# First expert product with the weights stationary, row tiles in a fixed order, eight weight subtractions moved

**Profiler page.** The page is one execution under the profiler, slowest core; times in us unless marked ns, Lnnn a source line. Parts: engine busy times, 40 slices in busy tenths (PEclk is TensorE's granted clock), DMA queues, the critical chain, the costliest instruction groups (busy, mean ns, idle before and its releaser), DMA issues. The chain is left out here.

```text
span 208.3 us, 4285 instructions
## 1 busy us (share of the span) xinstructions
PE 171.4 (82%) x1168; PEld 133.8 (64%) x1169; DVE 132.9 (64%) x365; ACT 112.7 (54%) x284; POOL 76.1 (37%) x125
## 2 busy tenths in 40 slices
PE   6799799974998889999731867999999999999700
PEld 6689678652886679878521834776667766777400
DVE  0216956789877866787878815357866678666730
ACT  2366555693778677768650016555665546655200
POOL 4381243447044112211310430234445544464440
PEclk9999999999699999999985589999999999999965
DMA  4999996798025866771600010001100111001100
GB/s 137 314 296 362 298 226 158 245 355 323 25 74 176 256 189 254 268 271 49 204 27 0 4 46 25 28 0 55 33 25 25 37 50 32 28 19 35 50 5 14
DMA packets 17005, 26.13 MB, mean 125 GB/s; under 512 B 1738, under 2 KB 13284, under 8 KB 16992
## 3 DMA queue, kind: packets, MB, share of 16 engines
q1 hardware_dynamic: 14848, 22.74, 35.1%
q0 software_dynamic: 1472, 2.71, 4.7%
q10 hardware_dynamic: 672, 0.52, 0.8%
HBM read 24.12 MB, written 2.37 MB: 127 GB/s over the span
## 5 line engine op out<-in xcount | busy, mean ns | idle before, releaser
L438 ACT ACTIVATE work<-bank 128x224 f32<-128x224 f32 (+3 forms) x66 | 30.1, 457 | 35.6 <-PE bank L904 14.3
L647 DVE TENSOR_TENSOR w_all<-w_all 128x1024 bf16<-128x1024 f32 x32 | 38.1, 1218 | 0.0
L574 ACT ACTIVATE work<-bank,b1T 128x128 f32<-128x128 f32 x88 | 26.4, 373 | 17.9 <-PE bank L1128 17.9
L438 ACT ACTIVATE w_all<-w_all 128x1024 f16<-128x1024 f32 x32 | 33.2, 1051 | 0.0
L323 POOL TENSOR_TENSOR st<-st 112x1 f32<-112x1 f32 (+1 forms) x27 | 10.8, 401 | 53.5 <-DVE st L627 53.5
L839 DVE CAST work<-work 128x256 f16<-128x256 f32 x44 | 13.5, 307 | 19.2 <-ACT work L574 19.2
L389 POOL DMA_INDIRECT work<-x_rows,idx_in x13 | 15.1, 1160 | 26.1 <-DVE idx_in L818 10.3
L1139 PE MATMUL bank<-w_all,work 128*128 x88 | 24.0, 273 | 0.3 <-DVE work L841 0.2
L1140 PE MATMUL bank<-w_all,work 128*128 x88 | 24.0, 273 | 0.0
L1141 PE MATMUL bank<-w_all,work 128*128 x88 | 24.0, 273 | 0.0
L892 PE MATMUL bank<-work 128*112 128x112 f32 (+2 forms) x72 | 16.4, 352 | 5.4 <-DVE work L799 3.5
(11 more groups left out here) (168 smaller groups left out, 335.8 us busy)
## 6 DMA issues: line engine op xcount, KB each, us to landing
w_all<-in_L_ffn_w SPq DMA_DIRECT2D x32, 512.0 KB, 9.7
work<-in_ctx SPq DMA_DIRECT2D x8, 375.0 KB
x_rows<-x SPq DMA_DIRECT2D x8, 112.0 KB, 2.5
work<-in_x SPq DMA_DIRECT2D x1, 448.0 KB, 10.2
work<-in_x SPq DMA_DIRECT2D x1, 336.0 KB, 5.9
wqk_s<-in_L_attn_W_qk ACTq DMA_DIRECT2D x1, 256.0 KB, 3.9
w_all<-in_L_xattn_Wq SPq DMA_DIRECT2D x1, 256.0 KB, 6.0
w_all<-in_L_attn_W_v ACTq DMA_DIRECT2D x1, 256.0 KB, 6.8
```

The source lines that it names most:

```text
L438: return act.activation(dst, src, ACT.Copy, scale=scale)
L574: last = act.activation(hid[:, c * P:(c + 1) * P], bank[2 + h][:, k * P:(k + 1) * P], ACT.Relu, bias=b1T[:, bass.ds(e * FC + c, 1)])
L647: dve.tensor_tensor(low(i // 4, i % 4, 0, QW), raw(i, 0, QW), high(i // 4, i % 4, 0, QW), ALU.subtract).then_inc(s["lo_ready"], 1)
```

**Timings so far.**

| what | value |
|---|---|
| time before, median of 3 runs | 214.64 us (210.52 to 214.76) |
| profiled execution, its own time | 210.05 us |
| span of that profile | 208.3 us |
| PE busy | 171.4 us, 82% |
| DVE busy | 132.9 us, 64% |
| ACT busy | 112.7 us, 54% |
| POOL busy | 76.1 us, 37% |
| PE in the chain that ended last | 32% |
| last routing step on DVE ends, first tile's rows on PE | 116.7 us, 120.79 us |
| last scatter issued | 202.40 us |

**Reference program.**

```python
# 8 sequences of 112 rows (896 rows of 256 numbers), 8 experts, 1024 hidden units, f32
x = layernorm(x + causal_attention(x))               # first attention
x = layernorm(x + cross_attention(ctx, ctx, x))      # second attention, 375 context rows
top_idx = argmax(x @ gate_w.T + gate_b + expert_bias)  # one expert for each row
for e in range(8):
    mask = top_idx == e
    h = relu(x @ w1[e] + b1[e])                      # 256 -> 1024, the first product
    y = h @ w2[e] + b2[e]                            # 1024 -> 256, the second product
    out = out + mask * y
x = layernorm(x + out)
```

**Patch.** Before, the rows were the stationary side of the first product, four times three products of 512 columns a tile. Now 128 x 128 blocks of the weights are stationary and the 128 rows of the tile move, 48 products a tile; the result has the hidden units on the partitions, and the transposes and the copies ahead of them are gone. Tiles 0 to 7 are the first tile of each expert, at addresses known when the kernel is built. Tiles 8 to 10 are always computed too; an expert's further rows lie there, and SyncE copies the first weights of these tiles (1 MB each) to fixed places in SBUF. Tiles from 11 on stand under conditions. Rows are gathered into a ring of six buffers. Six subtractions leave the attention stages for tiles 0 to 5 (one each); with the two that already stood behind the routing, eight are there.

```diff
-        HIGH_SECOND = [3, 2, 3, 2, 2, 2, 2, 2, 4]
+        HIGH_MIDDLE = [1, 1, 1, 1, 1, 1, 0, 0, 0]
+        HIGH_LATE = [1, 0, 1, 0, 0, 0, 0, 0, 0]
         LOW_FIRST = [0, 0, 1, 1, 1, 1, 1, 2, 1]
-        LOW_EARLY = [0, 2, 1, 1, 0, 0, 2, 1, 1]
-        LOW_LATE = [4, 0, 2, 1, 2, 2, 0, 1, 0, 2]
+        LOW_EARLY = [0, 2, 1, 1, 0, 0, 1, 1, 0]
+        LOW_LATE = [4, 0, 2, 1, 2, 1, 0, 0, 0]
...
+        def first_weights(i, at, n, part):
+
+            if i < E:
+                return part(i, 0, at, n), part(i, 1, at, n)
+            k = i - E
+            e, q = (E, 0) if k == 0 else (E, 2) if k == 1 else (0, 0)
+            return part(e, q, at, n), part(e, q + 1, at, n)
...
+            sp.wait_ge(s["used_ready"], 2)
+            sp.wait_ge(s["lo_ready"], QUARTERS)
+            for k in range(ALWAYS - E):
+                e = sp.value_load(spill_expert[0:1, k:k + 1], min_val=0, max_val=E - 1)
+                if k == 2:
+                    sp.wait_ge(s["h1_psum"], 1)
+                    for copied in spill_in[:2]:
+                        sp.wait_ge(copied, 16)
+                to = (0 if k == 2 else 4 * E + 2 * k) * QW
+                sp.dma_start(w_all[:, to:to + 2 * QW], w_all[:, bass.ds(e * 4 * QW, 2 * QW)]).then_inc(spill_in[k], 16)
...
+            def gather(i):
+
+                pool.indirect_dma_start(xg[i % RING], None, x2_rows, bass.IndirectOffsetOnAxis(ap=row_in[:, i:i + 1].bitcast(U32), axis=0),
+                                        bounds_check=last_row, oob_is_err=False).then_inc(gathered[i % RING], 16)
+
+            def scatter(i):
+
+                pool.wait_ge(s["o_ready"], i + 1)
                 waited(pool)
                 pool.indirect_dma_start(out.rearrange("b s d -> (b s) d"),
-                                        bass.IndirectOffsetOnAxis(ap=idx_out[u][:, :].bitcast(U32), axis=0),
-                                        y3n[u], None, bounds_check=last_row, oob_is_err=False).then_inc(scattered[u], 16)
+                                        bass.IndirectOffsetOnAxis(ap=row_out[:, i:i + 1].bitcast(U32), axis=0),
+                                        y3n[i % 2], None, bounds_check=last_row, oob_is_err=False).then_inc(scattered[i % 2], 16)
...
+            for i in range(RING):
+                gather(i)
             pool.wait_ge(s["used_ready"], 2)
-            used = pool.value_load(slots_used[0:1, 0:1], min_val=TILES, max_val=SLOTS)
+            used = pool.value_load(tiles_used[0:1, 0:1], min_val=E, max_val=COLS)
+            pool.wait_ge(s["rows_out_ready"], 1)
+            for i in range(ALWAYS):
+                rstd(3, i, P)
+                if i + RING < ALWAYS:
+
+                    pool.wait_ge(s["y3_ready"], i + 1)
+                    gather(i + RING)
+                scatter(i)
...
+            split_hi(3)
...
+            def relu_half(i, e, h):
+
+                act.wait_ge(s[f"h{h}_psum"], i + 1)
+                for k in range(FC // 2):
+                    c = h * FC // 2 + k
+                    if k % 2 == 0 and i:
+                        act.wait_ge(s[f"lo{c // 2}_ready"], i)
+                    bias = b1T[:, e * FC + c:e * FC + c + 1] if isinstance(e, int) else b1T[:, bass.ds(e * FC + c, 1)]
+                    last = act.activation(hid[:, c * P:(c + 1) * P], bank[h][:, k * P:(k + 1) * P], ACT.Relu, bias=bias)
+                    if k % 2 == 1:
+                        last.then_inc(s[f"h{c // 2}_ready"], 1)
...
-                        for h in range(2):
-                            act.wait_ge(s[f"pre{h}_psum"], n + 1)
-                            copy(pre[:, h * FH:(h + 1) * FH], bank[h][:, :]).then_inc(s[f"pre{h}_ready"], 1)
-                        for h in range(2):
-                            act.wait_ge(s[f"hT{h}_psum"], n + 1)
-                            for k in range(FC // 2):
-                                c = h * FC // 2 + k
-                                last = act.activation(hid[:, c * P:(c + 1) * P], bank[2 + h][:, k * P:(k + 1) * P], ACT.Relu,
-                                                      bias=b1T[:, bass.ds(e * FC + c, 1)])
-                                if k % 2 == 1:
-                                    last.then_inc(s[f"h{c // 2}_ready"], 1)
-                                if c == 1:
-                                    rows_hi(n + 1, 1 - u)
...
+            rows_hi(0)
+            split_hi(2)
+            for i in range(ALWAYS):
+                e = i if i < E else spill[i - E]
+                relu_half(i, e, 0)
+                if i + 1 < ALWAYS:
+                    rows_hi(i + 1)
+                relu_half(i, e, 1)
+                if i in (1, 2):
+                    split_hi(1)
...
-            split_lo(LOW_LATE[B + 1])
...
+            split_lo(2)
...
+            def residual(i):
+
+                if i:
+                    dve.wait_ge(s["o_ready"], i)
+                else:
+                    dve.wait_ge(s["rows_out_ready"], 1)
+                dve.wait_ge(s["y3_psum"], i + 1)
+                dve.tensor_tensor(y3, bank[4 + i % 2][:, 0:D], xg[i % RING], ALU.add).then_inc(s["y3_ready"], 1)
+                ln_mean(3, y3, P, i)
+                ln_merge(3, P, i)
...
+            rows_lo(0)
+            for i in range(ALWAYS):
+                if i >= 2:
+                    residual(i - 2)
+                split_hidden(i, 0)
+                if i >= 2:
+                    finish_rows(i - 2)
+                split_hidden(i, 1)
+                if i + 1 < ALWAYS:
+                    rows_lo(i + 1)
+                split_hidden(i, 2)
+                split_hidden(i, 3)
+                if i < 6:
+                    split_lo(1)
+            for i in range(ALWAYS - 2, ALWAYS):
+                residual(i)
+                finish_rows(i)
...
+            def first_product(i, h, weights):
+
+                if i:
+                    pe.wait_ge(s[f"h{2 * h + 1}_ready"], i)
+                x_hi, x_lo = xgT_hi[i % 2], xgT_lo[i % 2]
+                for k in range(FC // 2):
+                    at = (h * FC // 2 + k) * P
+                    dst = bank[h][:, k * P:(k + 1) * P]
+                    his, los = weights(at, high), weights(at, low)
+                    for d in range(DC):
+                        pe.matmul(dst, his[d], x_hi[:, d, :], start=(d == 0), stop=False)
+                        pe.matmul(dst, his[d], x_lo[:, d, :], start=False, stop=False)
+                        last = pe.matmul(dst, los[d], x_hi[:, d, :], start=False, stop=(d == DC - 1))
+                last.then_inc(s[f"h{h}_psum"], 1)
+
+            def second_product(i, e):
+
+                if i >= 2:
+                    pe.wait_ge(s["y3_ready"], i - 1)
+                dst = bank[4 + i % 2][:, 0:D]
+                for c in range(FC):
+                    if c % (FC // 4) == 0:
+
+                        pe.wait_ge(s[f"lo{c * 4 // FC}_ready"], i + 1)
+                    q, at = DC + c * D // QW, c * D % QW
+                    hi, lo = (w[:, c * P:(c + 1) * P] for w in (hid_hi[i % 2], hid_lo[i % 2]))
+                    pe.matmul(dst, hi, high(e, q, at, D), start=(c == 0), stop=False)
+                    pe.matmul(dst, lo, high(e, q, at, D), start=False, stop=False)
...
-            def first_product(e, u, h):
-
-                for d in range(DC):
-                    pe.matmul(bank[h][:, :], xgT_hi[u][:, d, :], high(e, d, h * FH, FH), start=(d == 0), stop=False)
-                    pe.matmul(bank[h][:, :], xgT_lo[u][:, d, :], high(e, d, h * FH, FH), start=False, stop=False)
-                    last = pe.matmul(bank[h][:, :], xgT_hi[u][:, d, :], low(e, d, h * FH, FH), start=False, stop=(d == DC - 1))
-                last.then_inc(s[f"pre{h}_psum"], 1)
-
-            def flip_hidden(n, h):
-                pe.wait_ge(s[f"pre{h}_ready"], n + 1)
-                for k in range(FC // 2):
-                    c = h * FC // 2 + k
-                    last = pe.transpose(bank[2 + h][:, k * P:(k + 1) * P], pre[:, c * P:(c + 1) * P], ident[:, :])
-                last.then_inc(s[f"hT{h}_psum"], 1)
...
-            def slot(t, u, e, e_before):
-
-                n = 2 * t + u
-                pe.wait_ge(s["xgT_lo_ready"], n + 1)
...
+            flip_rows(0)
+            for i in range(ALWAYS):
+                pe.wait_ge(s["xgT_lo_ready"], i + 1)
+                if i < E:
+                    pe.wait_ge(s["lo_ready"], 4 * i + 2)
+                else:
+                    pe.wait_ge(spill_in[i - E], 16)
                 for h in range(2):
-                    first_product(e, u, h)
-                if e_before is not None:
-                    pe.wait_ge(s["y3_ready"], n)
-                for h in range(2):
-                    if e_before is not None:
-                        second_product(e_before, 1 - u, n - 1, range(h * FC // 2, (h + 1) * FC // 2))
-                    flip_hidden(n, h)
-                    if h == 0:
-                        flip_rows(1 - u, t + u)
-                        if u == 1:
```

(155 more changed lines are left out.)

144 lines of the change are left out of this document (30 added, 114 removed).

**Estimate beforehand.** TensorE bounds the tiles, VectorE next at 5.8 us each. Savings of 7.5 (tiles), 1 (first tile), 3 (ahead of routing) and 1 us (drain) take 210.05 to 197.5 us, set to 199 us for the median; range 193 to 206 us.

**Effect.** The edit saved 7.2% of the run time.

| | median | lowest to highest |
|---|---|---|
| before | 213.02 us (4 runs) | 210.52 to 214.76 |
| changed | 195.67 us (4 runs) | 194.94 to 196.69 |

The ratio is 0.9279, with a 95% interval of 0.9197 to 0.936: the changed kernel is faster by about 7%. Medians in this document are over all runs of a kernel; ratios leave out runs in a slower state (here those over 1.5% above the kernel's fastest), so a ratio can differ from the quotient of two medians. The profiled execution took 194.94 us, with a span of 193.1 us beside 208.3 us.

The account below looks back on a forecast made before the run.

Parts of the forecast that it names:

- TensorE bounds the tiles, and the weight loads of 48 short products stay hidden: Tiles: TensorE never idle in 6.55 us; eight transposes (0.87 us) go, 48 products cost 2.65 us, about 5.7 us a tile.
- The fear that a pair would cost 0.11 us: First product: weight load plus 128-column product 0.11 us, so 5.3 us, tile 8.3 us, kernel about 226 us; chance of slower 0.06.
- 5.8 us a tile, set by VectorE's busy time plus a subtraction: Tiles: VectorE's 4.6 us plus a 1.2 us subtraction in tiles 0 to 5; 0.75 us saved times ten, 7.5 us.
- 3 us ahead of the router by moved subtractions: Late attention steps ahead of the routing: subtractions of 1.21 us each leave VectorE there, counted as 3 us saved.
- The first tile gains 1 us: First tile: loses its copy and transposes ahead of the next row split, 1 us saved.
- one tile's share of 0.75 us: Each of ten tiles: saving per tile at 5.8 us a tile, 7.5 us in all.
- The drain, the end behind the last tile, gains 1 us: End of the last tile: two blocks of transposes and a copy go, 1 us saved.
- Set 1.5 us on top for the median: Whole kernel: 197.5 us raised to 199 us, as the median before lay 4.6 us above the profiled run.
- The sum, 197.5 us: Whole kernel: all savings, 12.5 us, off the profiled 210.05 us.

**Why the prediction was right, and where its steps were off.**

The forecast was 199 us, in a range of 193 to 206 us; the kernel took 195.67 us. The main cause of the gain is the direction of the first product. With the rows made stationary again and everything else of the change kept, the kernel took 209.8 us in place of 197.6 us on the same chip, where the kernel before took 211.4 us; its three lowest runs were still 9.5 us above the changed kernel. TensorE's time is two thirds of it: with eight idle transposes a tile, which nobody waits for, the stretch from the first rows to the end grew by 8.1 us (a slow clock of 1.6 us in the first tile taken off), and with the old product by 11.9 us. Of the last 3.8 us, 2.5 us lie at both ends of the tile stage and go, as the traces have it, with the chain of copy out, transpose and relu; 1.3 us lie in the running tiles, where in the kernel with the old product TensorE waits 0.36 us between two tiles for VectorE's split of the rows.

Step by step:

- *TensorE bounds the tiles, and the weight loads of 48 short products stay hidden*: right. The first product takes 2.68 us against 2.60 us before, 0.056 us for each product, and a tile falls from 6.55 to 5.63 us where nothing else binds. The reading behind it was sound: eight loads with short products in 0.32 us, at most 0.04 us each. The fear that a pair would cost 0.11 us, as a transpose does, was wrong. That TensorE is never idle in a tile was not quite so: between a tile's bias and the next first product 0.24 us passed before, 0.11 us now. Those 0.13 us a tile are the part of the 0.92 us that the forecast did not have.
- *5.8 us a tile, set by VectorE's busy time plus a subtraction*: the average over eight tiles is 5.81 us (46.48 us), but that is luck, for two errors cancel. Tiles without a bound VectorE take 5.63 us; three tiles take 5.99 to 6.17 us, because VectorE's turn holds 0.5 us of waiting for GpSimd besides its work, which a busy sum leaves out. With the six moved subtractions left out all of these tiles took 5.63 us, 1.4 us less in all.
- *3 us ahead of the router by moved subtractions*: mis-sized. It measured 2.26 us from the last row maximum to the router, and 2.23 us by putting the subtractions back. Of this, 1.6 us lie ahead of TensorE's transposes (the flip) of the last rows for the router and 0.7 us behind them, where two subtractions of 2.35 us ran up to the router's first operation. The forecast missed that TensorE's clock stood beside them: at 1.2 GHz its gate products ended only 0.13 us earlier, so the whole 0.7 us comes only when the clock stays up as well. In three kernels with the subtractions moved it did not, and the stretch took 10.2 us in place of 9.84 us. The forecast also did not net the move: the tiles give 1.4 us back, and with the subtractions put back the kernel took 197.9 us beside 197.6 us. The move is worth about 1 us by the profiles and nothing that the times can tell.
- *The first tile gains 1 us*: it sized only the copy and the transposes ahead of the next split. With one tile's share of 0.75 us the sum held 1.75 us up to the end of tile 0's second product; it measured 2.31 us.
- *The drain, the end behind the last tile, gains 1 us*: too small. With the share of one more tile the sum held 1.75 us from the bias of tile 8 to the end; it measured 3.98 us. The old product alone is 3.1 us of it (1.65 us as idle transposes, the rest as the chain), and 0.9 us belong to the rest of the change, as with the old product and all else kept the end was 0.9 us shorter than before.
- *Set 1.5 us on top for the median*: wrong step. The sum, 197.5 us, was already high, since the stretches gave 15.2 us in all and not 12.5 us; the spread of the first median did not carry over, and the changed kernel's median, 195.67 us, lies 0.7 us from its profiled execution.

The fixed order, constant addresses and ring of six, a large part of the diff, brought 0.3 us net in the tile stage when the product was turned back: 1.2 us gained at the two ends, 0.9 us lost in the running tiles to the later split of the rows. In the changed kernel the 0.13 us from one tile to the next may be theirs too; no run has the new direction without them.

**What to carry to other kernels.**

Where a product's result must be transposed for the next product, choose the operand that stays stationary so that it comes out transposed; here 48 products of 128 columns cost TensorE 2.68 us against 2.60 us for 12 of 512, and the transposes, 0.87 us a tile, and their chain at both ends were free to win. Moving work out of one stage is to be netted against the stage that takes it: 2.2 us gained, 1.4 us given back, by the turn of an engine with its waits (6.16 us) and not by its busy sum. Compare traces by stretches between fixed marks, for a variation of 3 us ahead of them can hide or feign the effect. And look at what an experiment does beside the one thing it is made for: here the kernel with the old product also had VectorE split the rows later.

**What the runs showed of the hardware.**

- TensorE's clock in the first tile differed between kernels with the same instructions on TensorE up to there. The changed kernel ran it at 2.4 GHz in two profiles, with windows at 1.00; with eight idle transposes a tile, and with six subtractions left out, most of it ran near 1.2 GHz, with windows at 0.54 to 0.61, which cost 1.6 us. In these two the rows landed 0.93 and 0.91 us after TensorE's idle time began ahead of the flip, in the two undisturbed profiles after 0.40 and 0.32 us, and in the three other kernels, where the windows behind it are at 1.00 too, after 0.20 to 0.74 us. No run varied this time alone.
- GpSimd waits for VectorE's subtractions. In the changed kernel GpSimd's one-column addition took 1.11 to 1.14 us in all six cases in which it began 0.13 to 0.17 us into a subtraction on VectorE, and 0.18 to 0.21 us in the 21 others; the subtraction itself kept its 1.22 us. One of each, from the late attention:

```profile
99.59 1.23 DVE L667 TENSOR_TENSOR w_all<-w_all 128x1024 bf16<-128x1024 f32 x1
99.72 1.14 POOL L342 TENSOR_TENSOR st<-st 112x1 f32<-112x1 f32 x1 [4.42 <-DVE st L647]
...
104.08 0.19 POOL L342 TENSOR_TENSOR st<-st 112x1 f32<-112x1 f32 x1 [2.59 <-DVE st L647]
```

  The Trainium skill's page "SBUF — State Buffer" says, under "SBUF: two separate sides", of the port pair that the two share that it is an exclusive lock held for a whole instruction; the 1.14 us, which end with the subtraction, agree. The same may lie behind GpSimd's second step in the tiles, 0.71 to 0.77 us in six tiles of the changed kernel and 0.57 us before; but with the subtractions out of the tiles, where VectorE bounds none, it mostly took 0.69 to 0.70 us too, and no run isolates it.
- Copies of 1 MB from SBUF to SBUF landed in 4.7 us, three of them in 8.3 us from first issue, while TensorE worked on tiles 5 to 7, and no tile waited for them.
